# An oscillator scan whose state is written a second time, into PSUM

## The diff under test

In stages 0 to 2 of a step `state` runs twice: first into a PSUM bank (`q_ps`), which the next tanh and square read, and then into SBUF, as before, for all other readers, which wait for a semaphore of its own (`q_ready`). Stage 3 writes SBUF alone. Bank 7, which held the up products, becomes the bank of q; the feed-forward products move to the GRU's four banks, and the waits of `gate_up` and `inputs` are altered to suit.

```diff
-        FIELD_BANK, RZ_BANK, N_BANK, GATE_BANK, UP_BANK = 0, 2, 4, 6, 7
-        gate_ps, up_ps = (ps[:, b, 0:FC * N].rearrange(...) for b in (GATE_BANK, UP_BANK))
-        down_ps = ps[:, GATE_BANK, 0:2 * N].rearrange("p (c n) -> p c n", c=2)
+        FIELD_BANK, RZ_BANK, N_BANK, Q_BANK = 0, 2, 4, 7
+        q_ps = ps[:, Q_BANK, 0:W]
+        def gate_ps(tile):   # bank RZ_BANK + tile % 2
+        def up_ps(tile):     # bank N_BANK + tile % 2
+        def down_ps(tile):   # bank N_BANK + tile % 2
...
 # GpSimd, osc
-                    pool.wait_ge(state_ready, 4 * t + i)
+                    pool.wait_ge(q_ready, 4 * t + i)
 # ScalarE, osc
-                if t or i:
-                    act.wait_ge(state_ready, 4 * t + i)
-                q = rec[:, row(t - 1), LAST, :] if i == 0 and t > 0 else rec[:, row(t), q_at(i), :]
+                if i:
+                    act.wait_ge(state_ready, 3 * t + i)
+                elif t:
+                    act.wait_ge(q_ready, 4 * t)
+                q = q_ps if i else rec[:, row(t - 1), LAST, :] if t > 0 else rec[:, row(t), q_at(0), :]
                 nc.scalar.activation(th[:], q, ACT.Tanh).then_inc(tanh_ready, 1)
...
-                nc.scalar.activation(sq[:], rec[:, row(t), q_at(i), :], ACT.Square).then_inc(sq_ready, 1)
+                nc.scalar.activation(sq[:], q_ps if i else rec[:, row(t), q_at(0), :], ACT.Square).then_inc(sq_ready, 1)
 # TensorE, osc
+                if t or i:
+                    pe.wait_ge(q_ready, 4 * t + i)
                 pe.wait_ge(tanh_ready, 4 * t + i + 1)
 # TensorE, gate_up
-                if tile > 0:
-                    pe.wait_ge(added_ready, tile)
+                if tile > 1:
+                    pe.wait_ge(h_ready, (tile - 1) * TILE)
 # TensorE, inputs
-                if tile > 1:
-                    pe.wait_ge(h_ready, (tile - 1) * TILE)
+                pe.wait_ge(added_ready, tile + 1)
 # VectorE, cubic
                 dve.wait_ge(sq_ready, 4 * t + i + 1)
+                if i:
+                    dve.wait_ge(q_ready, 4 * t + i)
 # VectorE, state
-                STT(out=rec[:, row(t), q_at(i + 1), :], in0=field(t, i), scalar=A[i], in1=rec[:, row(t), sum_at(i), :], op0=M,
-                    op1=AD).then_inc(state_ready, 1)
+                sum_i = rec[:, row(t), sum_at(i), :]
+                if i < 3:
+                    STT(out=q_ps, in0=field(t, i), scalar=A[i], in1=sum_i, op0=M, op1=AD).then_inc(state_ready, 1)
+                STT(out=rec[:, row(t), q_at(i + 1), :], in0=field(t, i), scalar=A[i], in1=sum_i, op0=M,
+                    op1=AD).then_inc(q_ready, 1)
```

More of the change, by code:

```diff
@@ L1208, in scan_stage @@
         ps = ctx.enter_context(nc.psum_tensor("s_ps", [P, 8, 512], F32))
-        FIELD_BANK, RZ_BANK, N_BANK, GATE_BANK, UP_BANK = 0, 2, 4, 6, 7
-        gate_ps, up_ps = (ps[:, b, 0:FC * N].rearrange("p (c n) -> p c n", c=FC) for b in (GATE_BANK, UP_BANK))
-        down_ps = ps[:, GATE_BANK, 0:2 * N].rearrange("p (c n) -> p c n", c=2)
+        FIELD_BANK, RZ_BANK, N_BANK, Q_BANK = 0, 2, 4, 7
+        q_ps = ps[:, Q_BANK, 0:W]
+        def gate_ps(tile):
+            return ps[:, RZ_BANK + tile % 2, 0:FC * N].rearrange("p (c n) -> p c n", c=FC)
+        def up_ps(tile):
+            return ps[:, N_BANK + tile % 2, 0:FC * N].rearrange("p (c n) -> p c n", c=FC)
+        def down_ps(tile):
+            return ps[:, N_BANK + tile % 2, 0:2 * N].rearrange("p (c n) -> p c n", c=2)
         def field(t, i):
@@ L1225, in scan_stage @@
         field_ready, state_ready, clipped = sem("r_field_ready"), sem("r_state_ready"), sem("r_clipped")
+        q_ready = sem("r_q_ready")
         h_clipped, scaled_ready, terms_ready = sem("r_h_clipped"), sem("r_scaled_ready"), sem("r_terms_ready")
@@ L1481, in fill @@
                 if group > 0:
-                    pe.wait_ge(state_ready, 4 * FILL_STEPS * group)
+                    pe.wait_ge(q_ready, 4 * FILL_STEPS * group)
                 pe.wait_ge(drive_ready, 4 * (group * FILL_STEPS // DRIVE_STEPS) + 4)
@@ L1572, in gate_up @@
             def gate_up(tile):
-                if tile > 0:
-                    pe.wait_ge(added_ready, tile)
+                if tile > 1:
+                    pe.wait_ge(h_ready, (tile - 1) * TILE)
                 pe.wait_ge(a_ready, tile + 1)
-                for w, out, signal in ((gate_w, gate_ps, gate_done), (up_w, up_ps, up_done)):
+                for w, out, signal in ((gate_w, gate_ps(tile), gate_done), (up_w, up_ps(tile), up_done)):
                     if w is up_w:
@@ L1594, in down @@
                 pe.wait_ge(fuse_ready, tile + 1)
+                out = down_ps(tile)
                 for x in (f_hi, f_mid):
@@ L1599, in down @@
                         for c in range(FC):
-                            mm = nc.tensor.matmul(down_ps[:, n], down_w[:, c, n * P:(n + 1) * P], x[:, c, :],
+                            mm = nc.tensor.matmul(out[:, n], down_w[:, c, n * P:(n + 1) * P], x[:, c, :],
                                                   start=n == 0 and c == 0 and x is f_hi, stop=True,
@@ L1717, in state @@
                     dve.wait_ge(sum_ready, 4 * t + i + 1)
-                STT(out=rec[:, row(t), q_at(i + 1), :], in0=field(t, i), scalar=A[i], in1=rec[:, row(t), sum_at(i), :], op0=M,
-                    op1=AD).then_inc(state_ready, 1)
+                sum_i = rec[:, row(t), sum_at(i), :]
[3 more added lines that the diff above has]
+                    op1=AD).then_inc(q_ready, 1)
             def clipped_q(t):
-                dve.wait_ge(state_ready, 4 * t + 4)
+                dve.wait_ge(q_ready, 4 * t + 4)
                 STT(out=rec[:, row(t + 1), q_at(0), :], in0=rec[:, row(t), LAST, :], scalar=CLAMP, in1=lowest_q[:],
@@ L1733, in third @@
             def third(t):
-                dve.wait_ge(state_ready, 4 * t + 2)
+                dve.wait_ge(q_ready, 4 * t + 2)
                 dve.wait_ge(run_third_ready, t + 1)
@@ L1777, in gate_scaled @@
                 dve.wait_ge(gate_done, tile + 1)
-                TT(gate[:], gate_ps, per_feature(half_gs, FC), M).then_inc(gate_ready, 1)
+                TT(gate[:], gate_ps(tile), per_feature(half_gs, FC), M).then_inc(gate_ready, 1)
             def up_scaled(tile):
                 dve.wait_ge(up_done, tile + 1)
-                TT(up[:], up_ps, per_feature(us, FC), M).then_inc(up_ready, 1)
+                TT(up[:], up_ps(tile), per_feature(us, FC), M).then_inc(up_ready, 1)
             def gated_silu(tile):
@@ L1796, in down_scaled @@
                 dve.wait_ge(down_done, tile + 1)
-                TT(added[:], down_ps, per_feature(ds_, 2), M).then_inc(added_ready, 1)
+                TT(added[:], down_ps(tile), per_feature(ds_, 2), M).then_inc(added_ready, 1)
             def new_x(tile):
```

## The computation

```python
def _derivative(q, p, drive, coupling, bias):
    i_couple = jnp.tanh(q) @ coupling.T
    dq = q - q ** 3 / 3.0 - p + drive + i_couple + bias
    dp = EPSILON * (q + ALPHA - BETA * p)
    return (dq, dp)

def _rk4_step(q, p, drive, coupling, bias):
    dq1, dp1 = _derivative(q, p, drive, coupling, bias)
    dq2, dp2 = _derivative(q + 0.5 * DT * dq1, p + 0.5 * DT * dp1, drive, coupling, bias)
    dq3, dp3 = _derivative(q + 0.5 * DT * dq2, p + 0.5 * DT * dp2, drive, coupling, bias)
    dq4, dp4 = _derivative(q + DT * dq3, p + DT * dp3, drive, coupling, bias)
    q_next = q + DT / 6.0 * (dq1 + 2 * dq2 + 2 * dq3 + dq4)
    ...
```

## The kernel as it stood

| what | before |
|---|---|
| time, median of 3 runs | 711.82 us (710.64 to 711.85) |
| span of the profiled execution (slowest core) | 710.0 us |
| VectorE busy | 555.8 us (78%) |
| TensorE busy, products | 604.9 us (85%) |
| ScalarE busy | 291.8 us (41%) |
| GpSimd busy | 356.7 us (50%) |
| chain of waits, by engine | DVE 35%, PE 27%, ACT 13%, issue 8%, POOL 1% |
| chain of waits, tanh of the oscillator (L1390) | 8% |
| first and last `state` of the oscillator (L1718) | 110.6 and 646.4 us |

### Profiler output for the unedited kernel

The page is one execution under the profiler, slowest core; times in us unless marked ns, Lnnn a source line. Parts: engine busy times, 40 slices in busy tenths (PEclk is TensorE's granted clock), DMA queues, the critical chain, the costliest instruction groups (busy, mean ns, idle before and its releaser), DMA issues.

```text
span 710.0 us, 42054 instructions; the slowest of 8 cores (705.4 to 710.0 us)
## 1 busy us (share of the span) xinstructions
PE 604.9 (85%) x16006; PEld 524.6 (74%) x16006; DVE 555.8 (78%) x3864; ACT 291.8 (41%) x1634; POOL 356.7 (50%) x1487
## 2 busy tenths in 40 slices
PE   7899764688989889888888889999999988989773
PEld 3346543587888888878878788898998878878661
DVE  4564758889888988987778788888888999897645
ACT  2455242334646435633343444443334434433211
POOL 4579784555554544555545554445445555452310
PEclk9999755555555555555555555555555555555557
DMA  6930000000000000000000000000000000000000
GB/s 160 323 115 2 1 1 2 4 5 4 5 5 5 5 5 5 4 5 5 5 5 5 4 5 6 4 5 6 4 5 5 5 5 4 5 5 12 1 1 8
DMA packets 4734, 13.49 MB, mean 19 GB/s; under 512 B 946, under 2 KB 2290, under 8 KB 4404
## 3 DMA queue, kind: packets, MB, share of 16 engines
q1 hardware_dynamic: 4384, 10.60, 5.0%
q10 hardware_dynamic: 148, 0.20, 0.1%
HBM read 10.54 MB, written 0.26 MB: 15 GB/s over the span
## 4 chain that ended last, share of the span: by engine, by line
DVE 35%; PE 27%; ACT 13%; issue 8%; POOL 1%; DVEq 0%; POOLq 0%; ACTq 0%
PE s_ps L1495 11%; ACT r_th L1390 8%; DVE r_rec L1718 8%; DVE r_rec L1707 7%; DVE r_th_mid L1693 5%; PE s_ps L1514 5%; DVE r_rec L1699 4%; ACT r_sq L1393 3%; DVE c_diff L1766 2%; PE s_ps L1584 2%; PE s_ps L2154 2%; ACT c_n L1458 2%; PE s_ps L1623 2%; PE s_ps L2192 1%; DVE c_n_in L1761 1%
## 5 line engine op out<-in xcount | busy, mean ns | idle before, releaser
L1495 PE MATMUL s_ps<-r_th,w_c_mid 128*128 128x2 bf16 x2048 | 177.3, 170 | 52.6 <-ACT r_th L1390 51.7
L1390 ACT ACTIVATE r_th<-r_rec 128x4 f32<-128x4 f32 x512 | 105.1, 205 | 245.8 <-DVE r_rec L1718 241.3
L1495 PEld LDWEIGHTS s_ps<-r_th,w_c_mid 128*128 128x128 bf16 x2048 | 136.0, 104 | 81.7 <-ACT r_th L1390 73.2
L1337 POOL TENSOR_TENSOR r_scaled<-r_coef,r_rec 128x8 f32<-128x8 f32 x512 | 102.3, 200 | 173.7 <-DVE r_rec L1707 89.9
L1495 PE MATMUL s_ps<-r_th,w_c_hi 128*128 128x2 bf16 x2048 | 166.8, 165 | 0.0
L1514 PE MATMUL s_ps<-hidden,w_hh_hi 128*128 128x2 bf16 x1536 | 145.6, 165 | 3.4 <-DVE hidden L1743 3.3
L1350 POOL TENSOR_TENSOR r_rec<-r_scaled,r_rec 128x8 f32<-128x8 f32 x512 | 104.7, 204 | 81.9 <-POOL r_scaled L1337 19.5
L1514 PE MATMUL s_ps<-hidden,w_hh_mid 128*128 128x2 bf16 x1536 | 145.4, 165 | 0.0
L1495 PEld LDWEIGHTS s_ps<-r_th,w_c_hi 128*128 128x128 bf16 x2048 | 141.6, 107 | 0.4
L1514 PE MATMUL s_ps<-c_h_mid,w_hh_hi 128*128 128x2 bf16 x1536 | 134.7, 165 | 0.0
L1495 PE MATMUL s_ps<-r_th_mid,w_c_hi 128*128 128x2 bf16 x2048 | 126.9, 166 | 0.5 <-DVE r_th_mid L1693 0.2
(11 more groups left out here) (343 smaller groups left out, 1559.2 us busy)
## 6 DMA issues: line engine op xcount, KB each, us to landing
l_w<-in_w_gate_up SPq DMA_DIRECT2D x1, 1408.0 KB, 18.6
g_w_f<-in_gate_w SPq DMA_DIRECT2D x1, 768.0 KB, 7.3
g_w_f<-in_up_w SPq DMA_DIRECT2D x1, 768.0 KB, 9.2
g_w_f<-in_down_w SPq DMA_DIRECT2D x1, 768.0 KB, 11.4
g_ih<-in_w_ih SPq DMA_DIRECT2D x1, 768.0 KB, 13.3
c_w<-in_w_hh SPq DMA_DIRECT2D x1, 768.0 KB, 15.3
l_qkv<-in_w_qkv SPq DMA_DIRECT2D x1, 768.0 KB, 20.4
l_w<-in_w_down SPq DMA_DIRECT2D x1, 704.0 KB, 20.3
```

The lines of the kernel that those rows point to most:

```text
L1337: TT(scaled[:], coef[:, i], h_i, ALU.mult).then_inc(scaled_ready, 1)
L1390: nc.scalar.activation(th[:], q, ACT.Tanh).then_inc(tanh_ready, 1)
L1495: return nc.tensor.matmul(out[:, n * B:(n + 1) * B], w[:, m, n * P:(n + 1) * P], x[:, m], start=False, stop=True, skip_group_check=True)
```

## A guess before measuring

It took the kernel to be bound by the oscillator's loop through VectorE, ScalarE and TensorE, four times a step. 10 us gained less 6 to 8 us lost gave about 3 to 4 us net: 708 us, between 698 and 717.

## On the chip

Slower: a run takes 3.3% more time than it did.

With the change the kernel takes 735.76 us (median of 4 runs, 735.44 to 737.43) where the kernel before took 711.72 us: 24.0 us more, ratio 1.0334 with a 95% interval of 1.0317 to 1.0351. It is slower, outside the range of the prediction and on the other side.

What follows compares the result with a forecast made beforehand.

Steps and rivals of the forecast that it cites:

- the coupling products' new wait: On TensorE ahead of the coupling products: the wait comes 0.08 us later but has more slack than that.
- The gain: Tanh and square reading PSUM: 50 ns less in three of four stages, counting in about 207 stages, 10 us.
- The cost of the second update: On VectorE: rest of the tanh about 0.07 us later behind wide operations, 90 to 120 stages, 6 to 8 us lost.
- The moved banks: Feed-forward products' PSUM banks: the move should cost nothing, its new waits being met before TensorE gets there.
- The strongest way to the other side: On VectorE: wide operations as many as light stages, or PSUM writes 30 ns slower; about 716 us; slower overall 0.31.

## Looking back

### Why the prediction was wrong

**The main cause.** The change makes TensorE wait for q in SBUF (the second update) and then for the tanh, ahead of the stage's first coupling product. The product's weight load keeps the wait issued first, and the tanh's, which comes last in time, becomes an instruction of its own before it. From the tanh's end to the first product it then takes 0.15 us (median) instead of 0.06, on the loop that sets the time, in 511 of the 512 stages; about half of that lengthens the loop. With the two waits in the other order the changed kernel took 716.2 us instead of 735.8; with the one wait added ahead of the tanh's the kernel before took 736.3 us instead of 712.0, and behind it 712.2.

**The step that failed** is that the coupling products' new wait costs nothing, because it comes 0.08 us later and has more slack than that. The slack was there: the update in SBUF ends 0.15 us before the tanh's end in three of four stages and 0.24 us in stage 0 (medians). But a wait is also an instruction with a place: put ahead of the late one it changes which of the two the product's weight load carries, and that cost 19.6 of the 24.0 us. The trace before shows such a pair ahead of a coupling product in one stage alone (at 552 us), so no row gave the cost; the order of the two statements was in the diff.

**The gain was mis-sized.** 50 ns for each tanh came from a GRU tanh of 155 ns that starts while a square is still running. The tanh itself takes 173 ns from PSUM and 205 ns from SBUF, the square 168 and 193 ns, and the update that writes PSUM 170 ns where the one into SBUF took 162; in the stage looked at with nothing else on VectorE 0.02 us remain (0.41 us from the update to the rest of the tanh, 0.43 before). The 10 us forecast were 2.6 us: with the tanh's wait first on TensorE, the kernel took 718.8 us with tanh and square put back on SBUF, and 716.2 us with them on PSUM.

**The cost of the second update** was sized too high, at 6 to 8 us; taken away with TensorE's wait for it (and no reader of PSUM) it freed 2.7 us (718.8 to 716.2 us). That it hides where VectorE is idle and pushes out the rest of the tanh behind a wide operation held in the stages looked at: 0.48 us from the update to the rest of the tanh where it had been 0.44, so 0.04 us and not the 0.07 forecast. By the prediction's own terms, 10 us gained and 6 to 8 lost, the net was 2 to 4 us and not 3 to 4; that changes little here.

**The moved banks** cost nothing, as predicted: with them alone the kernel took 712.06 us against 712.22.

**Not seen at all** was the wait ahead of the cubic term, 384 instructions on VectorE that never wait: 716.15 us with it, 712.06 us without, in a kernel otherwise as before but for the banks. VectorE's pauses lie where it goes on to another block of 128 instructions, and the added waits move these places: 24 pauses over 0.15 us with them and 14 without.

**The strongest way to the other side** was named as wide operations or a slow write to PSUM, at 716 us. With the tanh's wait first on TensorE the kernel does end there, at 716.2 us, but by luck: 4.1 us of that are the cubic term's wait, which was in no term.

### What to carry to other kernels

Ahead of an instruction that needs several events, issue the wait for the latest event first, so that the instruction itself carries it and the waits of their own are met in time; each group of waits in a latency-bound loop is worth this look, and a diff that adds one is to be read for its order and not only for its slack. This is shown here for TensorE (712.15 against 736.25 us); no run compares the two orders on another engine. A duration read off an operation that runs close behind another is not that of the same operation after an idle engine; take it from a row with the same neighbours. Before an extra wait is added for safety, see whether another one already implies it: in the kernel with the moved banks alone the square that the cubic term waits for had itself waited for the same state, and there the extra wait was pure cost, 4.1 us.

TensorE's wait for the second update is not one to drop. The Trainium skill says in "PSUM — Partial Sum Buffer", section "PSUM bank collisions raise a hardware error", that two engines must not be in the same bank and partitions at once, whatever the columns; the second update reads the bank into which the products add. No run here tried it without that wait.

### What the runs showed that was not expected

511 waits more in TensorE's queue cost nothing when the tanh's wait stays on the product (712.15 us) and 24 us when it does not (736.25 us). 384 waits more in VectorE's queue cost 4.1 us although each was met long before and the late event, the square, stayed on the instruction. Nor is it their own time: without the long stages' excess all stages together take 528.8 us before and 529.2 us with them. VectorE's pauses lie where it goes on to another block of 128 instructions, at nearly the same places on every core, and the waits move these places: 3.1 us of pauses over 0.15 us without them, 6.0 us with them.

The losses did not add up on the way in: the bad order of waits alone cost the kernel before 24.2 us (736.25 - 712.02), as much as the whole change, and taking it out of the changed kernel gave back 19.6 us. So the second update (2.7 us) and the cubic term's wait (4.1 us) cost little beside it. Why was not tested; that VectorE then has more idle time in a stage is a guess.

The profile named the second update as what the weight load waited for, 77.3 us in 211 waits, though it ends 0.15 us before the tanh, and 0.24 us in stage 0 (medians). A releaser in such a row can be the wait that the instruction carries, while the time is lost at another one that stands before it.
